# Order of the U1 matmuls and of the P transposes on TensorE in a causal attention + low-rank FFN kernel

**Profile.** One profiled execution on the slowest core, in us unless ns is written; L12 is line 12 of the kernel. 1 busy time (PEld: TensorE's weight loads), 2 busy tenths in 40 slices (PEclk: granted clock), 3 DMA queues, 4 the chain that ended last, 5 costly groups with the idle time before them and its releaser, 6 DMA issues.

```text
span 1608.7 us, 26838 instructions; the slowest of 8 cores (1606.0 to 1608.7 us)
## 1 busy us (share of the span) xinstructions
PE 1553.5 (97%) x8656; PEld 790.2 (49%) x8816; DVE 706.1 (44%) x1442; ACT 598.3 (37%) x1241; POOL 91.5 (6%) x137
## 2 busy tenths in 40 slices
PE   6999999999999999999999999999999999999996
PEld 2555455454445454454544544544554544455455
DVE  2437266445544364432645323536330733632154
ACT  3633613631463044620446400445510244641025
POOL 0021010001000100000000010000000000000000
PEclk9999999999999999999999999999999999999998
DMA  9899998665575623939245675345658344204601
GB/s 285 273 250 193 153 107 257 134 123 180 179 136 110 205 79 118 117 114 307 75 145 109 88 226 198 105 157 119 80 169 266 118 167 146 92 32 153 209 1 54
DMA packets 72049, 242.51 MB, mean 151 GB/s; under 512 B 4960, under 2 KB 10224, under 8 KB 61296
## 3 DMA queue, kind: packets, MB, share of 16 engines
q1 hardware_dynamic: 60320, 190.86, 36.3%
q0 software_dynamic: 11600, 49.93, 21.2%
HBM read 252.40 MB, written 52.43 MB: 189 GB/s over the span
## 4 chain that ended last, share of the span: by engine, by line
PE 94%; ACT 2%; issue 1%; DMA 1%; DVE 1%; DVEq 0%; SPq 0%; POOLq 0%; ACTq 0%
PE ps L698 28%; PE ps L666 27%; PE ps L753 7%; PE ps L855 7%; PE ps L649 7%; PE ps L743 7%; PE ps L682 3%; PE ps L639 2%; PE ps L807 2%; PE ps L770 2%; PE ps L627 2%; PE ps L781 1%; DMA wf<-wkt 1%; ACT p_sb L898 1%; ACT p_sb L975 0%
## 5 line engine op out<-in xcount | busy, mean ns | idle before, releaser
L698 PE MATMUL ps<-p_sb,x_ring 128*128 128x512 bf16 (+3 forms) x2248 | 463.1, 362 | 11.7 <-ACT p_sb L975 8.7
L666 PE MATMUL ps<-x_ring,zt 128*128 128x512 bf16 (+3 forms) x2169 | 443.5, 363 | 1.7
L698 PEld LDWEIGHTS ps<-p_sb,x_ring 128*128 128x128 bf16 x2304 | 218.4, 98 | 234.7 <-issue 10.3
L666 PEld LDWEIGHTS ps<-x_ring,zt 128*128 128x128 bf16 x2208 | 210.1, 98 | 226.9
L1024 DVE TENSOR_REDUCE nm<-ps 128x1 f32<-128x512 f32 (+2 forms) x288 | 185.7, 647 | 257.0 <-PE ps L666 250.2
L898 ACT ACTIVATE p_sb<-ps,nm 128x512 bf16<-128x512 f32 (+2 forms) x288 | 187.1, 652 | 237.4 <-DVE nm L1024 237.1
L916 ACT ACTIVATE zt<-ps,b_sb 128x512 bf16<-128x512 f32 (+1 forms) x288 | 174.6, 645 | 33.7 <-PE ps L743 31.8
L753 PE MATMUL ps<-zt,wf 128*128 128x512 bf16 (+1 forms) x569 | 150.4, 355 | 5.2 <-ACT zt L916 4.8
L743 PE MATMUL ps<-p_sb,wf 128*128 128x512 bf16 (+1 forms) x563 | 149.4, 355 | 1.3 <-DVE p_sb L1042 0.5
L1170 DVE CAST ot<-ps 128x512 bf16<-128x512 f32 x32 | 22.1, 692 | 274.7 <-PE ps L698 274.7
L888 ACT ACTIVATE ot<-ps 128x512 bf16<-128x512 f32 x32 | 19.1, 598 | 294.1 <-PE ps L698 294.1
(11 more groups left out here) (83 smaller groups left out, 963.4 us busy)
## 6 DMA issues: line engine op xcount, KB each, us to landing
x_ring<-xtb SPq DMA_DIRECT2D x67, 1024.0 KB, 5.4
x_ring<-xnb SPq DMA_DIRECT2D x48, 1024.0 KB, 6.4
xnb<-xn POOLq DMA_DIRECT2D x8, 2048.0 KB, 41.8
x<-xo SPq DMA_DIRECT2D x24, 512.0 KB, 9.9
xtb<-xt POOLq DMA_DIRECT2D x12, 1024.0 KB, 25.9
out<-x POOLq DMA_DIRECT2D x24, 512.0 KB, 7.8
x_ring<-xnb SPq DMA_DIRECT2D x16, 768.0 KB, 6.2
wf<-wvt SPq DMA_DIRECT2D x8, 512.0 KB, 18.4
```

What stands on the lines that cost most here:

```text
L666: mm = t.matmul(ps[b][:, 0:w], zt[:, ec * 512 + j * 128:ec * 512 + (j + 1) * 128], xs[:, off + ec * 512:off + ec * 512 + w], start=(ec == ...
L698: mm = t.matmul(ps[b][:, q0:512], ring[:, off + k * step:off + k * step + 128], P[:, p0 + q0:p0 + 512], start=(c == 0 and k == 0), stop=(c ...
```

**Starting point.**

- time, median of 3: 1611.42 us
- profiled execution: 1610.35 us, span of the slowest core 1608.7 us
- TensorE (PE) busy: 1553.5 us, 97%
- VectorE (DVE) busy: 706.1 us, 44%
- ScalarE (ACT) busy: 598.3 us, 37%
- TensorE's granted clock, mean by core: 0.994 to 0.998 of full speed

**Reference program.**

```python
def attn(x, Wq, Wk, Wv, Wo):                # x: (4, 8192, 1024)
    q, k, v = x @ Wq, x @ Wk, x @ Wv
    scores = einsum('bqk,bsk->bqs', q, k)   # causal, softmax over s, scale 1/32
    return softmax(mask(scores) / 32) @ v @ Wo
def ffn(x, U1, V1, b1, U2, V2, b2):         # 1024 -> 256 -> 4096 -> 256 -> 1024
    return gelu((x @ U1) @ V1 + b1) @ U2 @ V2 + b2
x = layernorm(x + attn(x))
x = layernorm(x + ffn(x))
```

**Patch.** On TensorE, both halves of U1 for group g-1 are given behind all score tiles of group g; before, the last score block stood between them. VectorE's order and the ring's numbering follow: VectorE rescales two early blocks, then takes the last row maximum, rescales two more, copies both U1 results, and rescales the rest. In the chunk loop, from c = 1 on, the transposes of chunk c+2 are given ahead of the sum's matmuls of chunk c; for c = 0 they stay behind.

```diff
         if g > 0:
             last = 2 * g + 1
             scores(g, range(last))
-            for j in range(3):
-                put(ring, ring_out, ("s", g, last, j), "exp")
-            put(ring, ring_out, ("p1", g - 1, 0), "p1")
-            put(ring, ring_out, ("s", g, last, 3), "exp")
-            put(ring, ring_out, ("p1", g - 1, 1), "p1")
+            scores(g, range(last, last + 1))
+            projected(g - 1, ())
             turns(g, early_turns(g))
             hidden(g - 1)
...
                 if g > 0:
-                    for ti in range(nt - 1):
+                    for ti in range(nt):
                         score_tiles(g, ti)
-                    score_tiles(g, nt - 1, range(3))
-                    ffn_in(g - 1, 0)
-                    score_tiles(g, nt - 1, range(3, 4))
-                    ffn_in(g - 1, 1)
+                    for rc in range(2):
+                        ffn_in(g - 1, rc)
                     for c, j in early_turns(g):
                         turn_tile(g, c, j)
...
                 for c in range(nt):
                     for j in range(4):
                         emptied(("t", g, c, j))
+                    ahead = later_turns(g, c + 2) if c + 2 < nt else []
+                    if c > 0:
+                        for _, j in ahead:
+                            turn_tile(g, c + 2, j)
                     if c < nt - 2:
                         for e in range(2):
                             values_chunk(g, e, c)
-                    if c + 2 < nt:
-                        for _, j in later_turns(g, c + 2):
+                    if c == 0:
+                        for _, j in ahead:
                             turn_tile(g, c + 2, j)
...
                     for c, j in early[:2]:
                         rescale(g, c, j)
-                    ffn_in(g - 1, 0)
                     row_max(g, nt - 1, 3)
-                    for c, j in early[2:]:
+                    for c, j in early[2:4]:
                         rescale(g, c, j)
-                    ffn_in(g - 1, 1)
+                    for rc in range(2):
+                        ffn_in(g - 1, rc)
+                    for c, j in early[4:]:
+                        rescale(g, c, j)
                     for c, j in early:
                         turn_out(g, c, j)
```

**Forecast.** The prediction took TensorE to bound the kernel, busy for 1553.5 of 1608.7 us, so only its idle time could be won. It summed 1611.4 - 6.7 + 0.6 = 1605.3 us, range 1602.5 to 1609.5.

**Outcome.** The edit hardly moved the run time (-0.37%).

The changed kernel takes 1605.36 us (median of 6), the kernel before 1611.42 us in the runs beside it (median of 5): a ratio of 0.9963, 95% interval 0.9949 to 0.9976, so about 6 us (4 to 8) are gone. Every time here is the median of the fast runs; some runs were 4 to 20% longer, with the granted clock lower on one die, and are left out. The profiled execution's slowest core has a span of 1603.3 us against 1608.7 us.

The account below looks back on a forecast made before the run.

Parts of the forecast that it names:

- The wait at the end of the chunk loops gone: End of seven groups' chunk loops: TensorE's wait for ScalarE's copies, about 0.95 us each, would go; 6.7 us won.
- No new wait for banks at the loop's start: Chunk loop's start: VectorE's last adds end at 686.04 us, chunk 3's third tile starts near 686.9, so no new wait.
- The U1 part: U1 stretch: last early transpose and first V1 matmul come about 0.1 us later in six groups; 0.6 us added.
- The way to slower: Chunk loops: hidden-layer banks freed 0.7 us later, 0.5 us bank wait at the start, end wait half gone; 1616 us.
- The sum: Whole kernel: 1611.4 us before, less 6.7 us, plus 0.6 us, gives 1605.3 us.

**Why the prediction was right, and where its terms were off.**

The main cause: at the end of seven of the eight chunk loops TensorE stood still for 1.1 us, because the last transposes were directly followed by matmuls that read ScalarE's copies of them. The new order puts 8 ready matmuls (1.73 us) between. The wait fell from 8.7 us in 8 places to 1.2 us in one; with that order alone the kernel was 7.6 us faster (ratio 0.9953), and with it in just the last such step of each loop 6.9 us (0.9957), against 6 us (0.9963) for the whole change. The 1.6 us between 7.6 and 6 us are what moving U1 costs: with that alone the kernel took 1.8 us more.

- *The wait at the end of the chunk loops gone, 7 x 0.95 = 6.7 us won.* Right in mechanism, too small in size. The step took off one missing matmul record (0.22 us) from the listed 1.16 us, but left out that a matmul's or transpose's listed end lies about 0.16 us behind the point where a next one could start (379 ns listed, 216 ns apart). Ten transposes from 702.79 us at 0.056 us each are over at 703.35 us, and the next matmul began at 704.46: 1.11 us. The loop of group 4 became 1.10 us shorter, and all seven together 7.6 us.
- *No new wait for banks at the loop's start.* Right: the transposes of chunks 2 and 3 run as one block of 24 in 1.50 us. The forecast put the last bank's release 0.9 us ahead of its use, read from VectorE's timeline before; after, it was 0.8 us ahead.
- *The U1 part, two rescales moved behind both casts of U1's results, 0.1 us in each of six groups, 0.6 us lost.* Right in sign and place, too small in size: over all groups the stretch from the last score block to the first U2 matmul grew by 1.6 us, and with the U1 part alone the kernel took 1612.57 against 1610.88 us, 1.8 us more (0.3 to 3.2), 1.5 us by its trace. The term was read from group 4 of the slowest core, where V1 was about 0.15 us later than on core 3 for a wait of its own, so that the new wait showed as 0.16 us there and as 0.31 us on core 3. What the trace shows is that two rescales stand behind the second U1 cast on VectorE, and the fifth of the tiles transposed early waits 0.3 us (listed) for them, six times, where before a smaller hole stood ahead of the sixth. No run moved the rescales alone. TensorE's matmuls are the same in number; only their order changed.
- *The way to slower, in each loop 0.7 us for the bunched casts, 0.5 us for banks, the end wait half gone.* None of the three came. Of the 0.7 us cast most runs while TensorE does the 16 transposes that need nothing from it (1.06 us), and the copies end 0.87 us before the matmuls that need them.
- *The sum, 1605.3 us.* Measured 1605.36 us. That the sum came out this close is luck: both terms were about 1 us too small, with opposite signs. By the traces, 7.6 us less and 1.6 us more leave 6.0 us, and by the times of the parts, 7.6 and 1.8, 5.8 us, beside 6.0 us measured for the whole.

U2's wait for the Gelu did not move (4.8 us before, 4.7 us after): ScalarE loads the Gelu's table only when the first V1 tile is there, 1.28 us in both traces, although it idled 2.29 us before that load in the kernel before and 4.16 us in the changed kernel:

```profile
651.42 1.28 ACT L916 ACT_TABLE_LOAD   x1 [2.29 <-PE ps L743]
```

```profile
649.53 1.28 ACT L915 ACT_TABLE_LOAD   x1 [4.16 <-PE ps L740]
```

The Trainium skill (ScalarE: Activation LUTs, "What ACT_TABLE_LOAD costs") states about 1283 ns for the load, which the trace bears out, and about 1380 ns of drain besides, which these traces neither show nor rule out: the first Gelu follows the load at once, and ahead of the load ScalarE idles.

**What to carry to other kernels.**

In a software-pipelined loop look at the last step: where its producer (here a transpose with a copy on another engine) is directly followed by the consumer, the wait of one round trip is paid once per loop, and moving one block of independent work between them was all that counted here. Compare the length of that work (1.73 us) with the wait (1.1 us) and check the banks it needs; the steady steps gained nothing from it. On the helper engine it may pay to give what the bottleneck needs first ahead of copies that have to wait for it: rescales placed behind a cast that VectorE itself waited 1.03 us for cost TensorE 1.6 us over six groups, about 0.3 us each time. That they cost nothing when given ahead of that cast was not tried. And a cost read from one group of one core can be off by half (0.16 and 0.31 us here): add it up over all groups, or compare the same core.

**What the runs showed of the hardware that was not expected.**

Matmuls of 512 columns, each with its own weights, follow each other at 216 ns (8 in 1.73 us) while each is listed with 379 ns, and transposes of 128 columns at 56 ns while listed with 219 ns. So a hole in TensorE's records is listed about 0.16 us shorter than the time lost, and a missing record makes it 0.22 us longer; in these traces the starts of the weight loads were free of both. The Trainium skill (TensorE: Matmul & The Clock Gate, "Back-to-back issue gap") gives about 216 ns for an isolated gap at 512 columns and about 131 ns for a sustained stream; the trace shows the first in a sustained stream.

The waits of 1.1 us cost only themselves: the granted clock was 1.00, the 2.4 GHz level, in the chunk loop of group 4 in both kernels (columns: window and length, busy us and instructions of PE, PEld, DVE, ACT, POOL, granted clock, DMA share, GB/s; the kernel before, then the changed one):

```profile
683.96:704.68 20.72, 19.46 (x164) 11.97 (x166) 7.21 (x19) 8.48 (x16) 0.00 (x0) 1.00 0.18 31
```

```profile
682.06:701.46 19.40, 19.40 (x166) 11.85 (x164) 7.21 (x19) 8.38 (x16) 0.00 (x0) 1.00 0.23 29
```
